# Unread bf16 products of the identity in the gated attention loops of an eight-core four-layer kernel

### What is the reference?

```python
h = _layernorm(x, axis=-1) * (1 + ca) + sa
x = x + ga * _L1_attn_ref(h, ...)
h = _layernorm(x, axis=-1) * (1 + cb) + sb
x = x + gb * _L1_ffn_ref(h, ...)
...
def step(S, inp):                       # inside the gated attention, over tokens
    q_t, k_t, v_t, g_t = inp
    S = S * jnp.exp(g_t)[..., None] + k_t[..., None] * v_t[..., None, :]
    o_t = jnp.einsum('bhk,bhkv->bhv', q_t, S)
    return (S, o_t)
```

### Which lines change?

A helper `keep_busy` issues `n` products of the identity matrix, its float32 columns read as bf16, 128 x 128 by 128 x 512, into a PSUM bank; nobody reads them, and the bank is written anew by the real products behind them. It is called once ahead of each loop (16 products in layer 0, 8 in layer 1) into bank 7, and with 2 products ahead of every group of small products, into the first bank of the group. That makes 32 products more in layer 0 and 40 more in layer 1.

```diff
@@ -102,6 +102,13 @@
 
 def repeat(ap, n):
     return ap.rearrange("p (o a) -> p o a", o=1).broadcast_to([ap.shape[0], n, ap.shape[1]])
+
+
+def keep_busy(nc, m, bank, n):
+
+    one = m.ident.bitcast(BF16)
+    for _ in range(n):
+        nc.tensor.matmul(m.ps[:, bank, :], one[:, 0:P], repeat(one, 2), start=True, stop=True)
 
 
 END = 8
@@ -363,6 +370,7 @@
 
     pairs = g.heads // 2
     pe.wait_ge(s["proj_read"], len(jobs))
+    keep_busy(nc, m, 7, 16 if g.layer == 0 else 8)
 
     def scores(n, pair):
         quarter, c = divmod(n, CHUNKS)
@@ -370,6 +378,7 @@
         job = n * pairs + pair
         if job >= 3:
             pe.wait_ge(s["picked"], job - 2)
+        keep_busy(nc, m, 2 * (job % 3), 2)
         for lev in range(LEVELS + 1):
             if c == 0 and pair == 0 and lev < LEVELS:
                 pe.wait_ge(s["level"], quarter * (LEVELS + 1) + lev + 1)
```

### What does the profiler show before the change?

How to read it: one execution, slowest core, us unless ns; L and a number is a source line. 1 busy time by engine, 2 the same in 40 slices (tenths; PEclk the granted TensorE clock), 3 DMA queues, 4 the chain that set the end, 5 groups by cost and what they waited for, 6 DMA issues and landing times.

```text
span 1141.2 us, 25114 instructions; the slowest of 8 cores (1133.5 to 1141.2 us)
## 1 busy us (share of the span) xinstructions
PE 907.6 (80%) x10499; PEld 560.4 (49%) x10499; DVE 655.0 (57%) x1245; ACT 600.2 (53%) x1315; POOL 328.9 (29%) x409
## 2 busy tenths in 40 slices
PE   4576998789686479799859999478888988878875
PEld 4364444467553123344514344255656666665664
DVE  2783202686314799510467674657677776766763
ACT  2752412754323744221226566256777777766765
POOL 1012001001201000100322221646667574755651
PEclk9655999655687798899859899789999999999997
DMA  8000000200000000000023110311424324223120
GB/s 274 7 3 1 1 0 14 92 4 4 1 1 0 1 0 1 0 1 0 14 68 107 60 39 3 127 44 38 128 76 120 85 92 113 92 58 89 39 70 9
DMA packets 15297, 53.47 MB, mean 47 GB/s; under 512 B 2528, under 2 KB 5648, under 8 KB 13648
## 3 DMA queue, kind: packets, MB, share of 16 engines
q1 hardware_dynamic: 14464, 48.63, 14.6%
q10 hardware_dynamic: 720, 3.24, 0.9%
HBM read 31.29 MB, written 1.43 MB: 29 GB/s over the span
## 4 chain that ended last, share of the span: by engine, by line
issue 29%; PE 21%; DVE 15%; POOL 14%; ACT 8%; POOLq 6%; DMA 3%; DVEq 2%; SPq 1%; ACTq 1%
POOL arena L2217 6%; DVE arena L1233 5%; POOL arena L2208 4%; POOLq L2240 4%; PE ps L1322 2%; DVE arena L2079 2%; PE ps L1353 2%; PE ps L1873 2%; ACT arena L1976 2%; ACT arena L1964 2%; PE ps L1764 2%; POOL arena L2195 2%; PE ps L1341 2%; PE ps L1743 2%; PE ps L1123 2%
## 5 line engine op out<-in xcount | busy, mean ns | idle before, releaser
L1743 PE MATMUL ps<-arena,pack_tern 128*128 128x512 f32 x228 | 112.0, 627 | 14.5 <-ACT arena L1948 8.8
L827 PE MATMUL ps<-arena,pack_tern 128*128 128x512 f32 x256 | 110.4, 593 | 3.1 <-DVE arena L870 3.1
L249 POOL TENSOR_SCALAR rstd<-mv 128x2 f32<-128x2 f32 (+1 forms) x23 | 5.3, 230 | 365.8 <-DVE mv L222 365.3
L1514 DVE TENSOR_REDUCE arena<-ps 128x1 f32<-128x512 f32 x128 | 82.4, 686 | 34.8 <-PE ps L1322 34.2
L2208 POOL TENSOR_TENSOR arena<-arena 128x1024 f32<-128x1024 f32 x38 | 89.7, 2360 | 21.7 <-DVE arena L2084 21.7
L1123 PE MATMUL ps<-arena,pack_const 128*128 128x512 f32 x128 | 68.4, 665 | 23.7 <-DVE arena L1233 23.6
L1460 ACT ACTIVATE arena<-ps 128x1024 f32<-128x1024 f32 x64 | 65.5, 1023 | 37.5 <-PE ps L1341 37.3
L1976 ACT ACTIVATE arena<-ps,arena 128x64 f32<-128x64 f32 x304 | 66.0, 330 | 31.8 <-DVE arena L2106 31.8
L827 PEld LDWEIGHTS ps<-arena,pack_tern 128*128 128x128 f32 x256 | 48.5, 190 | 65.1 <-issue 60.3
L1233 DVE TENSOR_TENSOR_SCAN arena<-arena 128x1024 f32<-128x1024 f32 x32 | 71.4, 2280 | 8.4 <-PE ps L1123 4.8
L2217 POOL TENSOR_TENSOR arena<-arena 128x1024 f32<-128x1024 f32 x38 | 72.3, 1904 | 5.5 <-issue 0.2
(11 more groups left out here) (297 smaller groups left out, 1992.8 us busy)
## 6 DMA issues: line engine op xcount, KB each, us to landing
arena<-arena SPq DMA_DIRECT2D x57, 256.0 KB, 3.8
arena<-in_deep SPq DMA_DIRECT2D x5, 1600.0 KB, 9.0
pack_tern<-in_tern SPq DMA_DIRECT2D x2, 2888.0 KB, 14.3
arena<-in_deep SPq DMA_DIRECT2D x5, 1049.5 KB, 5.7
arena<-arena SPq DMA_DIRECT2D x32, 128.0 KB, 2.3
arena<-scr_k SPq DMA_DIRECT2D x16, 144.0 KB
arena<-in_deep ACTq DMA_DIRECT2D x3, 662.5 KB, 4.1
arena<-in_mod SPq DMA_DIRECT2D x4, 384.0 KB, 7.7
```

The lines of the kernel that those rows point to most:

```text
L827: last = T.matmul(m.ps[:, n % 8, :], w[:, k, j * P:(j + 1) * P], src[:, k, cols], start=k == 0, stop=k == HB - 1)
L1514: V.tensor_reduce(f.mp[n % 2][:, j:j + 1], m.ps[:, job_at(n, j) % 2, :], AX, ALU.max).then_inc(s["s_read"], 1)
L1743: last = T.matmul(m.ps[:, at + half, :], f.xa[:, f.at(t)], w.wqkv[:, j * INNER + half * BLK:j * INNER + (half + 1) * BLK], start=True, sto ...
```

### How long did it take before?

| | |
|---|---|
| median of 3 runs | 1147.09 us (1144.43 to 1158.16) |
| time of the profiled execution | 1143.0 us |
| its span, slowest core | 1141.2 us |
| spans of the 8 cores | 1133.5 to 1141.2 us |
| mean granted TensorE clock of the cores | 0.848 to 0.869 |
| TensorE busy | 907.6 us (80%), 10499 products |
| VectorE busy | 655.0 us (57%) |
| ScalarE busy | 600.2 us (53%) |
| GpSimd busy | 328.9 us (29%) |

### What was predicted before the run?

TensorE at 1.2 GHz was taken to bound layer 1's later tiles: 7.6 us gained there, up to 2.5 lost ahead of the loop, about 2 returned, layer 0 nearly even; together 8 us less, 1139 us, range 1127 to 1157 us.

### What happened to the run time?

Change in run time: +1.4%.

With the change the kernel takes 1158.41 us (median of 4 runs, 1157.24 to 1165.24), beside 1145.76 us for the kernel before in the same comparison; the ratio is 1.0137, 95% interval 1.0109 to 1.0165. Medians of times are over all runs, while ratios leave out runs in which the cores of one die ran slower at a lower clock, so a ratio here can differ by some tenths of a per cent from that of the medians. Measured once more, in another comparison, the ratio was 1.0099 (1.0068 to 1.0131). The forecast was 1139 us, with 1157 us as the upper bound.

The account below looks back on a forecast made before the run.

Parts of the forecast that it names:

- What sets the pace: Gated attention loops: TensorE at clock 0.50 paces layer 1's later tiles; VectorE, busy 7.69 of 8 us, paces 232 to 240 us.
- What the clock would give: Late layer 1 tiles at full clock: 8.00 to 6.3 us, extra products included, over about 4.5 tiles, 7.6 us gained.
- That the pairs would hold the clock: Both attention loops: dense full-width products may lift TensorE's clock from 1.2 to 2.4 GHz and hold it there.
- The way to the other side: Both loops: pairs don't hold the clock, each extra product costs some 0.43 us, 1163 us in all; chance a fifth.
- Start and end of the stage: Layer 1 attention: quicker start and turned output at the higher clock return about 2 us.
- Layer 0: Layer 0 attention: TensorE-bound for only three tiles, gaining about 0.5 us in each and losing 1 us at its start.

### Why the forecast of a gain was wrong

The main cause is that in the layer 1 loop the two unread products ahead of each group did not lift TensorE out of the 1.2 GHz level, and were simply added to an engine without idle time. On six of eight cores the granted clock stayed at 0.50 through the late tiles, and a tile of 128 tokens grew from 7.71 us to 9.42 us, 0.43 us for each of four extra products. The attention stage of layer 1 went from 111.9 to 121.2 us in the median of the cores, 9.4 us, beside 12.7 us between the medians of the whole kernel. Three runs show it from both sides. With the pairs alone that stage took 119.8 us; with only the rows of products ahead of the loops it took 114.4 us, and the kernel's ratio was 1.0033; with four products in place of two ahead of each group of layer 1 it took 110.6 us, at a ratio of 1.0008.

- **What sets the pace.** The forecast said that TensorE, at a granted clock of 0.50 and busy all the time, sets the pace of the late tiles of layer 1. Right: time added to TensorE came out as time of the tile. It also said that VectorE sets the pace before them, so that a faster TensorE would buy nothing there. Right too: with four products a group and the clock at 0.99 from 232 to 240 us on core 3, the tile that stood there took 10.6 us, no less than the 9.8 before. A longer TensorE did cost something there: in the changed kernel the two tiles ahead of the late ones went from 19.3 to 20.7 us.
- **What the clock would give.** It said that a tile would go from 8.0 to 6.3 us at full clock. The direction was right, and the gain was a little undersized: where the clock did rise, on core 0, the tile took 5.80 us, 1.9 less than the 7.71 us of an undisturbed tile at 0.50. The unread product was priced at up to 0.32 us here, from other products of the same shape; at 2.4 GHz a pair holds the engine for 0.52 us (271.41 to 271.93), 0.26 us each.
- **That the pairs would hold the clock.** This step failed. It was given three chances in five, on the ground that dense full-width work may lift the clock and hold it. The row of products ahead of the loop did lift it: with such rows alone the granted clock was 0.67 to 0.71 from 224 to 232 us, where it had been 0.50 on every core. In the changed kernel ten in a row took 4.02 us on core 1, and the first group behind them 1.43 us in place of 1.87, as these rows of its timeline show.

```profile
221.23 4.02 PE L111 MATMUL ps<-pack_const 128*128 128x512 bf16 x10 [4.79 <-ACT arena L500]
225.18 1.43 PE L394 MATMUL ps<-arena 32*32 32x32 f32 x108
```

- **What the pairs did in its place.** A pair between the groups didn't hold the clock; it was back at 0.50 by 232 us on that core and by 240 us on all eight. With four a group it stood at 1.00 on six cores from 256 to 280 us, and the tile was 6.66 us. With the layer's key weights in place of the identity, still two a group, the tile was 9.42 us and the kernel's ratio 1.0115. So two against four a group decided it here, and not the zeros of the identity; why two are too few is not shown.
- **The way to the other side.** The forecast named this very case, with the clock at 0.50 and 1163 us, at one chance in five. It priced the extra products at 1.7 us a late tile, and they cost 1.7 (9.42 less 7.71). Part of that is luck: it took 0.21 us for a product at 2.4 GHz, which no row shows, and a pair holds the engine for 0.99 us at 0.50 (267.27 to 268.26 on core 1), 0.50 us each, of which some comes back because the products around start sooner after one another. Its 1163 us came out too high: it charged every layer 0 tile 0.85 us, while the attention of layer 0 grew by 0.9 us in all, with the clock partly lifted there. The range ended at 1157 us, though this case, by its own sum, would lie above it: the range was cut too short for a chance of a fifth.
- **Start and end of the stage.** The sum took back about 2 us for a quicker start of the loop and quicker turning of the output behind it at the higher clock. This term failed too, even where the clock rose. With four products a group the first output products came 14.3 us after the loop's first product, against 11.9 us before, and from the last output products to the end of the stage it took 12.2 us against 10.5. Behind the loop's last wait, 4.0 us long, two products that take 0.70 us at 2.4 GHz took 1.22 us again on core 3, as at 1.2 GHz.
- **Layer 0.** Forecast as nearly nothing; with the products in layer 0 alone the ratio was 1.0015 (0.9997 to 1.0032), and its attention took 90.2 us against 89.5. Right in size.

The other 3 us of the 12.7 (1158.41 - 1145.76) aren't settled. In the profiled executions most of them, 2.5 us, lie in layer 3 to the end, where nothing was edited and where the cores of the kernel before differ by 9 us among themselves (581.8 to 591.2 us). The parts in between move with the clock: the feed-forward part of layer 1 took 53.7 or 53.8 us on the four cores of one die, where the granted clock was 0.67 or 0.68 between 304 and 350 us, and 48.4 to 49.8 us on the others, at 0.78 to 0.82. The attention of layer 2 took 111.5 us on those four cores and 111.8 to 114.8 us on the others. Over layer 1's feed-forward part and all of layer 2 this comes out nearly even, and such moves came in several runs with the products in other places.

The Trainium skill, in "TensorE: Matmul & The Clock Gate", section "What's actually happening", says that the array's default state is throttled and that activity releases it, by how busy TensorE has been. The row ahead of the loop agrees with it (the 1.43 us above). The loop shows the limit of reading "busy" off a profile: TensorE was busy 8.00 of 8 us at a granted clock of 0.50, with the products and without them (264 to 272 us).

### What carries over to other kernels?

Unread products pay only if they really move the granted clock; where they don't, an engine without idle time pays their full price, here 0.43 us each. So before adding them, ask whether the engine has idle time to put them in, and after, read the clock of the loop itself on every core, not the mean of the kernel: it rose here from 0.864 to 0.873 between the two slowest cores while the kernel got slower. Two a group were worse than none and worse than four, so such a change has to be tried at several amounts.

### What did the runs show of the hardware?

The granted clock can stay at the lower level while the profile shows no idle time at all. In the kernel before, the late tiles of layer 1 had TensorE busy 8.00 of 8 us (264 to 272 us) at 0.50; 216 of the recorded products of such a tile, in groups of 108, are on small blocks, most of them 32 x 32. One run can also show both levels with the same instructions: tiles of 9.42 us on core 1 and of 5.80 us on core 0, of which core 0 had run at 0.50 itself until about 266 us. What lets the clock rise on one core and not on another under the same load stays open, as does the smallest number of products that holds it: three a group wasn't tried.

The small products gain less from the clock than the wide ones: from 1.2 to 2.4 GHz a group of 108 went from 1.80 to 1.37 us, from its start to that of the next instruction, a factor of 1.31, while a pair of unread products went from 0.99 to 0.52 us, a factor of 1.9.
